# The reciprocal root of the layer-norm variances, moved from ScalarE and VectorE to one GpSimd power in the gather half of a graph kernel

**Trace summary.** The page is one execution under the profiler, slowest core; times in us unless marked ns, Lnnn a source line. Parts: engine busy times, 40 slices in busy tenths (PEclk is TensorE's granted clock), DMA queues, the critical chain, the costliest instruction groups (busy, mean ns, idle before and its releaser), DMA issues.

```text
span 1241.7 us, 21525 instructions
## 1 busy us (share of the span) xinstructions
PE 894.5 (72%) x5427; PEld 714.0 (58%) x5427; DVE 877.1 (71%) x3684; ACT 824.5 (66%) x2192; POOL 765.4 (62%) x810
## 2 busy tenths in 40 slices
PE   1487777878787878787773277777777778777772
PEld 1476766767666767676662155555555545555551
DVE  4787999999999999999976345555455555555541
ACT  0687787777787877777761267666676766766661
POOL 7576656565656665656300377777777777777543
PEclk9998999999999999999995577677677776777775
DMA  5277777778678886778742222223222232322210
GB/s 153 78 251 263 239 246 253 253 263 257 232 248 263 265 263 228 258 243 270 236 175 83 88 77 88 84 84 89 80 88 85 92 84 79 91 84 85 70 42 20
DMA packets 138723, 199.56 MB, mean 161 GB/s; under 512 B 23888, under 2 KB 94675, under 8 KB 138604
## 3 DMA queue, kind: packets, MB, share of 16 engines
q1 hardware_dynamic: 113388, 149.31, 37.1%
q0 software_dynamic: 25216, 48.88, 13.2%
HBM read 110.50 MB, written 90.42 MB: 162 GB/s over the span
## 4 chain that ended last, share of the span: by engine, by line
DVE 38%; PE 28%; ACT 14%; issue 9%; DMA 6%; SPq 2%; POOL 1%; DVEq 0%; ACTq 0%; POOLq 0%
PE bank L810 6%; PE bank L807 5%; DVE stats L1140 5%; PE bank L820 4%; DMA out_x<-xn 4%; DVE mg L1290 4%; DVE sel L1256 4%; PE bank L792 4%; PE bank L800 3%; DVE xn L1170 3%; DVE dnorm L1163 3%; ACT soft L963 3%; ACT soft L965 3%; ACT soft L967 3%; DVE stats L1147 2%
## 5 line engine op out<-in xcount | busy, mean ns | idle before, releaser
L536 POOL DMA_INDIRECT xs<-in_x,gsrc x197 | 187.4, 951 | 168.8 <-ACT snorm L865 119.2
L566 POOL DMA_INDIRECT x1s<-x_rows,gx x197 | 189.1, 960 | 148.3 <-DMA x_rows<-xdst 88.5
L573 POOL DMA_INDIRECT out_x<-xdst,sidx x197 | 196.3, 997 | 87.7 <-issue 64.7
L542 POOL DMA_INDIRECT xdst<-in_x,gdst x197 | 189.5, 962 | 60.1 <-issue 60.1
L820 PE MATMUL bank<-msg,same 128*128 128x128 f32 x394 | 107.2, 364 | 120.8 <-ACT msg L974 119.6
L820 PEld LDWEIGHTS bank<-msg,same 128*128 128x128 f32 x394 | 84.9, 253 | 176.1 <-issue 165.4
L855 ACT ACTIVATE nnorm<-xn,nmr,rstd 128x128 f32<-128x128 f32 x392 | 160.5, 480 | 0.0
L883 ACT ACTIVATE hT<-bank 128x512 f32<-128x512 f32 (+1 forms) x198 | 111.9, 586 | 71.5 <-PE bank L626 66.6
L748 PE MATMUL bank<-mg,sel 128*128 128x129 f32 x394 | 92.2, 318 | 77.5 <-DVE sel L1256 49.6
L671 PE MATMUL bank<-src_w,hT 128*128 128x128 f32 x784 | 111.5, 287 | 28.5 <-DVE xn L1170 28.5
L1383 DVE SCALAR_TENSOR_TENSOR act<-bank,b_col,soft 128x512 f32<-128x512 f32 (+1 forms) x50 | 37.2, 743 | 123.4 <-ACT soft L967 123.4
(11 more groups left out here) (188 smaller groups left out, 2397.3 us busy)
## 6 DMA issues: line engine op xcount, KB each, us to landing
xn<-in_x SPq DMA_DIRECT2D x49, 512.0 KB, 3.7
x_rows<-xn SPq DMA_DIRECT2D x49, 512.0 KB
out_x<-xn SPq DMA_DIRECT2D x49, 512.0 KB
edge_attr_transposed<-eaT SPq DMA_DIRECT2D x49, 256.0 KB
drow<-mirrored_dst SPq DMA_DIRECT2D x98, 128.0 KB, 3.4
x_rows<-xdst SPq DMA_DIRECT2D x49, 256.0 KB
eaT<-edge_attr_transposed SPq DMA_DIRECT2D x49, 256.0 KB, 3.7
eab<-in_edge_attr SPq DMA_DIRECT2D x48, 256.0 KB
```

The lines of the kernel that those rows point to most:

```text
L536: pool.indirect_dma_start(xs[:, b, t, :], None, x, bass.IndirectOffsetOnAxis(gsrc[:, k:k + 1], 0)).then_inc(got_src[b], 16)
L542: pool.indirect_dma_start(xdst[:, k, :], None, x, bass.IndirectOffsetOnAxis(gdst[:, k:k + 1], 0)).then_inc(got_dst[b], 16)
L566: pool.indirect_dma_start(x1s[:, r, t, :], None, x1_rows, bass.IndirectOffsetOnAxis(gx1[:, k:k + 1], 0)).then_inc(got_x1[r], 16)
L573: pool.indirect_dma_start(out, bass.IndirectOffsetOnAxis(sidx[:, k:k + 1], 0), xdst[:, k, :], None, bounds_check=N - 1, oob_is_err=False). ...
```

**Starting point.**

- median of three runs: 1241.23 us
- the profiled execution: its own time / span of its trace: 1243.5 / 1241.7 us
- busy over the span: TensorE / VectorE / ScalarE / GpSimd: 72% / 71% / 66% / 62%
- 300 to 580 us: TensorE / VectorE / ScalarE / GpSimd busy: 222.26 / 267.04 / 213.35 / 172.44 of 280 us
- chain that ended last, by engine: VectorE 38%, TensorE 28%, ScalarE 14%, issue 9%, DMA 6%

**Task.**

```python
def _layernorm(x, axis=-1, eps=1e-05):
    m = jnp.mean(x, axis=axis, keepdims=True)
    v = jnp.var(x, axis=axis, keepdims=True)
    return (x - m) / jnp.sqrt(v + eps)

# reference(...)
h = jnp.maximum(_layernorm(x, axis=-1), 0.0)
x = x + _L0_gnn_ref(h, edge_attr_128, src, dst, ...)   # attention: segment softmax over dst, weighted sums
h = jnp.maximum(_layernorm(x, axis=-1), 0.0)
x = x + _L1_gnn_ref(h, edge_index, edge_attr_128, ...) # filter network, segment sum over dst
```

**Change tried.**

`root` is new on GpSimd: it stands between the source gathers of group g and its destination gathers, and raises the variances of group g-2 to the power -0.5 in one operation of 128x16 elements against a tile of -0.5. For the last two groups it follows the last gather. VectorE's moments now leave the variance with epsilon already added (still five operations), and `scales` keeps only the last operation of the Newton function, between the same four other operations. ScalarE's log and exp leave the gather half. The second half keeps log, exp and Newton, with their constants adapted.

```diff
+            def root(g):
+
+                b = g % 2
+                pool.wait_ge(s_half, 1)
+                pool.wait_ge(s_mom, 5 * (g + 1))
+                if g >= 2:
+                    pool.wait_ge(s_ns, tiles_to(g - 1))
+                    pool.wait_ge(s_nd, tiles_to(g - 1))
+                    pool.wait_ge(s_nn, NT * (g - 1))
+                    pool.wait_ge(s_scale, g - 1)
+                nc.gpsimd.tensor_tensor(rstd[:, b, :], var1[:, b, :], minus_half[:, :], ALU.pow).then_inc(s_root, 1)
...
@@ in gather(g), between the source and the destination gathers
+                if g >= 2:
+                    root(g - 2)
...
@@ after the last gather
+            root(GE - 2)
+            root(GE - 1)
...
@@ ScalarE
-            for g in range(2):
-                guess_rstd(g, s_mom, s_lnv, s_guess, 0, LT)
...
-                if c + 2 < GE:
-                    guess_rstd(c + 2, s_mom, s_lnv, s_guess, 0, LT)
...
@@ VectorE
+            def scales(g, between):
+
+                b = g % 2
+                between(0)
+                between(1)
+                dve.wait_ge(s_root, g + 1)
+                v.scalar_tensor_tensor(out=nmr[:, b, :], in0=msum[:, b, :], scalar=-0.5,
+                                       in1=rstd[:, b, :], op0=ALU.mult, op1=ALU.mult).then_inc(s_scale, 1)
+                between(2)
+                between(3)
...
-            newton(0, s_guess, s_newt, 0, LT, nothing)
+            scales(0, nothing)
...
-                    newton(c + 1, s_guess, s_newt, 0, LT, between)
+                    scales(c + 1, between)
```

More of the change, by code:

```diff
@@ L126, in gnn_kernel @@
         mdif = sb("mdif", [P, 2, LT])
-        var4 = sb("var4", [P, 2, LT])
+        var1 = sb("var1", [P, 2, LT])
         ln_v = sb("ln_v", [P, 2, LT])
@@ L134, in gnn_kernel @@
         rden = sb("rden", [P, 2, 2])
+        minus_half = sb("minus_half", [P, LT])
         xdst = sb("xdst", [P, TILES, D])
@@ L235, in gnn_kernel @@
         s_const = sem("constants_made")
+        s_half = sem("exponents_made")
         s_zero = sem("edge_attr_zeroed")
@@ L255, in gnn_kernel @@
         s_mom = sem("moment_steps")
-        s_lnv = sem("ln_var_done")
-        s_guess = sem("rstd_guessed")
-        s_newt = sem("newton_steps")
+        s_root = sem("rstd_made")
+        s_scale = sem("scales_made")
         s_ns = sem("src_rows_normed")
@@ L515, in _ @@
             nc.gpsimd.memset(eab[:, :, :, :], 0.0).then_inc(s_zero, 1)
+            nc.gpsimd.memset(minus_half[:, :], -0.5).then_inc(s_half, 1)
             nc.gpsimd.memset(minus_log2[:, :], -LOG2).then_inc(s_const, 1)
@@ L844, in guess_rstd @@
                 act.wait_ge(moments, 5 * (g + 1))
-                act.activation(ln_v[:, b, lo:hi], var4[:, b, lo:hi], ACT.Ln, scale=0.25, bias=eps_col[:, 0:1]).then_inc(ln_done, 1)
+                act.activation(ln_v[:, b, lo:hi], var1[:, b, lo:hi], ACT.Ln).then_inc(ln_done, 1)
                 act.wait_ge(ln_done, g + 1)
@@ L851, in normalize_nodes @@
                     b = g % 2
-                    act.wait_ge(s_newt, 5 * (g + 1))
+                    act.wait_ge(s_scale, g + 1)
                     wait(act, s_tp, turned(g - 1, 3 + half) if g else 0)
@@ L1104, in moments @@
                 mean_e, mean_o = stats[:, b, lo:hi, 1], stats[:, b, lo:hi, 4]
-                dif, var = mdif[:, b, lo:hi], var4[:, b, lo:hi]
+                dif, var = mdif[:, b, lo:hi], var1[:, b, lo:hi]
                 v.tensor_tensor(dif, mean_e, mean_o, ALU.subtract).then_inc(steps_done, 1)
-                v.tensor_tensor(var, stats[:, b, lo:hi, 2], stats[:, b, lo:hi, 5], ALU.add).then_inc(steps_done, 1)
+                v.scalar_tensor_tensor(out=var, in0=stats[:, b, lo:hi, 2], scalar=EPS * D, in1=stats[:, b, lo:hi, 5],
+                                       op0=ALU.add, op1=ALU.add).then_inc(steps_done, 1)
                 v.tensor_tensor(msum[:, b, lo:hi], mean_e, mean_o, ALU.add).then_inc(steps_done, 1)
                 dve.wait_ge(steps_done, 5 * g + 1)
-                v.tensor_tensor(dif, dif, dif, ALU.mult).then_inc(steps_done, 1)
+                v.scalar_tensor_tensor(out=dif, in0=dif, scalar=0.25, in1=dif,
+                                       op0=ALU.mult, op1=ALU.mult).then_inc(steps_done, 1)
                 dve.wait_ge(steps_done, 5 * g + 4)
-                v.scalar_tensor_tensor(out=var, in0=var, scalar=4.0 / D, in1=dif,
+                v.scalar_tensor_tensor(out=var, in0=var, scalar=1.0 / D, in1=dif,
                                        op0=ALU.mult, op1=ALU.add).then_inc(steps_done, 1)
+            def scales(g, between):
[7 more added lines that the diff above has]
+                between(3)
             def newton(g, guessed, steps_done, lo, hi, between):
@@ L1122, in newton @@
                 dve.wait_ge(steps_done, 5 * g + 1)
-                v.scalar_tensor_tensor(out=u, in0=var4[:, b, lo:hi], scalar=4 * EPS, in1=u,
-                                       op0=ALU.add, op1=ALU.mult).then_inc(steps_done, 1)
+                v.tensor_tensor(u, var1[:, b, lo:hi], u, ALU.mult).then_inc(steps_done, 1)
                 between(1)
                 dve.wait_ge(steps_done, 5 * g + 2)
-                v.tensor_scalar(u, u, -0.125, 1.5, ALU.mult, ALU.add).then_inc(steps_done, 1)
+                v.tensor_scalar(u, u, -0.5, 1.5, ALU.mult, ALU.add).then_inc(steps_done, 1)
                 between(2)
@@ L1158, in normalize @@
                     b = g % 2
-                    dve.wait_ge(s_newt, 5 * (g + 1))
+                    dve.wait_ge(s_scale, g + 1)
                     wait(dve, s_tp, turned(g - 1, 1) if g else 0)
```

**After the run.** The kernel now needs 3.1% more time.

The kernel after takes 1278.36 us (median of four runs, 1277.32 to 1280.9) and the kernel before 1240.96 us: ratio 1.0308, 95% interval 1.0288 to 1.0328. It is 37.4 us slower. The spans of the two traces, 1275.8 and 1241.7 us, differ by 34.1 us; the execution traced before the change took 1243.5 us, 2.5 us over its median.

The account below looks back on a forecast made before the run. The prediction took VectorE to bound the gather half: 1241 us less 17 to 20 for its removed operations, one or two back for the first roots' wait, gives 1224 us, 8 times in 10 between 1208 and 1265.

Parts of the forecast that it names:

- VectorE bounds the gather half and GpSimd has room: Gather half, 300 to 580 us: VectorE busy 267.04 of 280 us; GpSimd idle 2.7 us a step, awaiting ScalarE's normed source rows.
- a power takes 1 to 2 us: The added GpSimd operation in each gather-half step: no row prices it; 1 to 2 us taken as likeliest.
- the bound that the prediction itself had set: GpSimd's step: 10 us of gathers and the handover leave about 2 us for the power in a 12.2 us step.
- the other side that it described: Gather half: a 4 us power makes GpSimd the limit, over 14 us a step, 1325 us; slower by over 0.2%: chance 0.23.
- a power of up to 2 us would end in time and leave the whole gain: Root asked for behind four source gathers, moments ready; VectorE wants it about 4 us later, so 1 to 2 us suffices.
- VectorE's removed operations give 17 to 20 us: Gather half: four small VectorE operations removed, 0.33 us a step, about 0.4 with gaps; 17 to 20 us over 50 groups.
- a microsecond or two is lost at the start: Start of the gather half: first roots wait for the third group's gathers, costing one or two us.

**Why the prediction was wrong.**

The prediction was 1224 us, with a range of 1208 to 1265; 1278.36 us were measured. The main cause: the power takes 2.97 us of GpSimd's time for each group, and GpSimd, with eight gathers of 1.25 us a step, hasn't that much free. Its step becomes 13.0 us where steps took 12.55 us in the main part and 11.39 us in the first six. The same powers added to the kernel before, on constants and read by nobody, made it 1272.07 us; the changed kernel with an addition of 0.23 us in place of the power, at the same place and with the same waits, took 1232.48 us. So 45.9 us of the changed kernel's time are the price of the power's length, and the rest of the change, with the work that it removes, gives 8.4 us.

- **That VectorE bounds the gather half and GpSimd has room** was right for the main part and wrong for its start. In the main part GpSimd idled 2.7 us a step. But from 44 to 104 us GpSimd gathered in the kernel before with a single wait of 0.34 us: it ran ahead without idle time, though the chain of waits of that stretch ran for 48% of it through stores and loads of node rows, and not through GpSimd. The first six steps have no sums to make, and with an addition in place of the power GpSimd sets their pace, 10.1 us each for eight gathers and the addition. The prediction took one average from 100 us on for all 50 groups.
- **That a power takes 1 to 2 us** is the step that failed. It was a guess that no row bore out. The power took 2.97 us on 128x16 elements, and the bound that the prediction itself had set, about 2 us of room in a step of 12.2 us, was broken. The reasoning behind the bound was right, and so was the other side that it described: GpSimd as the limit through the roots that VectorE waits for. That side was priced for a power of 4 us, with 1325 us. The same sum with 2.97 us gives 13.3 us a step, 0.7 us over 12.6, and so about 1274 us; 1278 were measured.
- **That a power of up to 2 us would end in time and leave the whole gain** was right on time and wrong on the gain. With the power on half the columns and an addition on the others, 1.9 us in all, the kernel took 1244.72 us, 0.27% more than before (interval 0.05% to 0.49%). In the 42 steps from group 7 on (counted from 0) VectorE waited for it 3.4 us in all, and they were 5.9 us shorter than before. But the scales of group 1 came 7.1 us later and the six steps behind them took 2.7 us more.
- **That VectorE's removed operations give 17 to 20 us** was close for VectorE's busy time (0.46 us a step, where 0.33 to 0.4 were counted) and too much for the kernel's time. Over the 42 steps from group 7 on, VectorE's busy time fell by 19.43 us with the addition in place of the power, and the stretch by 8.65 us. The rest turned into VectorE's waiting, most of it for the sums that ScalarE carries from tile to tile (10.3 us, where it was 1.4 us). With next to nothing in the power's place the change gave 8.4 us, about 0.7%.
- **That a microsecond or two is lost at the start** was too little. The root of group 1 stands behind the first power, four destination gathers and four source gathers, and its scales came 9.1 us later. The place alone makes 4.5 us of this, by the kernel with the addition. With the first two roots moved together behind the third group's gathers they came at 44.49 us, as before, but the kernel took 1275.41 us, only 3.0 us less, with intervals that overlap: with GpSimd full, little of the 8.9 us came back.

What stays open: the unread powers cost 31.2 us and the change 37.4 us. By place, at the starts of the scales, the unread powers lost 7.7 us up to group 7 and 22.4 us behind it, the change 18.5 and 16.7 us. So the change paid 10.8 us more at the start, where VectorE waits for its first roots, and 5.7 us less in the main part, where it has less work. That the removed work is what makes the main part cheaper is likely, but no run here shows it alone. Why VectorE, with less to do, waits longer for ScalarE's carried sums is not shown either.

**What to carry to other kernels.**

Before moving work to an engine that "has idle time", compare its idle time for each step with the measured length of the new operation, and do it for each stage: here 2.7 us of idle time in the main part and almost none in the first six steps stood against 2.97 us. An operation that no row prices should be measured before the sum is made, since here the sum turned on this one number. Time that is taken off the busiest engine comes back only as far as the next wait: 19.4 us less VectorE work shortened its stretch by 8.7 us.

**What the runs showed of the hardware.**

A power on GpSimd took 2.97 us for 128x16 and 1.71 us for 128x8: by these two shapes, an estimate of 0.157 us for each column of 128 (1.25 us over 8 columns) and about 0.46 us beside that. An addition of the same shapes took 0.230 and 0.192 us, 4.8 ns for each column, about a thirtieth. The power took 2.956 us on a tile of one constant and 2.965 us on the real variances, so these two sets of values made no difference that matters. The Trainium skill's GPSIMD Engine Reference, in the section "Performance versus the Vector engine", gives 4497 ns for an addition of 2048 columns, an estimate of 2.2 ns a column; the two additions here differ by about twice that for each column.

One gather of a tile's rows kept GpSimd busy for 0.95 to 0.97 us, with 0.30 us to the next gather, so 1.25 us each.

On VectorE hardly any slowing beside the longer GpSimd work is to be seen in the groups of instructions: the statistics of the node rows took 274 ns each from 100 to 580 us before, 270 ns after, and 272 ns beside the powers that nobody read. Of the groups from 100 to 580 us only the twelve backward scans over 12 rows were slower after by more than 5 ns, with 421 ns each in place of 386.
